# A transformer block with a routed feed-forward layer: routing one pair sooner, whole-row scatters for the last two batches, four banks for the last outputs, weights fetched ahead, 126 expert tiles

## The chip, the cores and the metric

The kernel runs on one core of a Trainium2 chip, in one launch. The metric is device time in microseconds. The core has five engines that run their own instruction streams and meet at semaphores: PE (TensorE, matrix products and transpositions), DVE (VectorE), ACT (ScalarE), POOL (GpSimd) and SP (SyncE, which here only issues DMAs). POOL issues the indirect DMAs, by which each of 128 rows goes to an address of its own.

## The reference

Eight batches of 512 tokens of width 128 pass through one block with two halves.

```
mod = (silu(c) @ wmod)            # six rows of 128 per batch: shift, scale, gate, twice
h = layernorm(x) * (1 + ca) + sa
x = x + ga * attention_1(h)       # 16 heads of 8, random-feature attention with running state
h = layernorm(x) * (1 + cb) + sb
xn = rmsnorm(h, gamma1)
q, k, v = xn @ q_w + q_b, ...     # 16 heads of 64, rotary positions on q and k
attn_out = causal_softmax(q k / 8) v @ o_w + o_b + xn
an = rmsnorm(attn_out, gamma2)
aff = softmax(an @ router_w + router_b)           # 31 experts
topv, topi = top_k(aff, 3)
routed = sum over the 3 experts of topv * (gelu(an @ w1_e + b1_e) @ w2_e + b2_e)
shared = gelu(an @ sh_w1 + sh_b1) @ sh_w2 + sh_b2
x = x + gb * (shared + routed + an + attn_out)
```

The kernel computes only the three chosen experts of each token. A token is sent as a row (128 numbers of `an`, the gate, the number of its slot) to its expert's region in DRAM, and the experts work on tiles of 128 such rows. An expert with n rows takes ceil(n / 128) tiles. 4096 tokens send 12,288 rows, so whatever the routing there are at most (12288 + 31 x 127) / 128 = 126 tiles.

## The kernel before

**Stages.** First the modulation rows and the first layer norm, where a loop over batches (`normalise` in `make_h`, on DVE) makes h; then the first attention; then the second norm, a loop over pairs of batches (`normalise` with two batches), whose results are transposed into `slab_x`. Then the pair loop; then the last routing; then the expert loop; then the gathering of the results and the stores.

**The pair loop.** A unit u of 64 is one pair of heads in one batch (8 pairs to a batch). In each unit PE projects q and k for unit u + 2, computes the scores of unit u in four row blocks (t = 0 to 3), transposes the probabilities (`turn`), makes the context product of unit u - 1 and one output product (`output`), 5 units behind. DVE takes the rows' minima, rotates, casts, scales the context and adds the output into `ao_all` (`add_output`). ACT takes exponentials (`exp_p(u, t)`), copies the transposed probabilities out (`save_pt`) and q and k (`save_raw`). POOL adds and subtracts parts; SP swaps halves of q and k by DMA. The order on each engine is written out by hand.

**Routing inside the loop.** When all 8 outputs of a batch b are added, its routing starts, one piece in each unit. `T_SQUARE, T_AN, ...` are the units, counted from 8 b, of: the squares and root (ACT, `t_squares`), the normalised rows (DVE, `make_an`), their transposition (PE, `turn_an`, copied out by ACT, `save_an`; POOL's `add_an` adds the rows to `ao_all`), logits, exponentials, affinities, the choice of three, the ranks within an expert (PE), the destinations (DVE). Then POOL scatters: `send(b, k)`, one k per unit, puts gate and slot of choice k beside the rows in `t_rows` and issues four indirect DMAs of 128 rows each. Because the three choices share the rows' buffer, each k waits until the scatters of the one before have landed. Batches alternate between two buffers; `t_squares(b)`, which writes its squares into the buffer of b - 2, waits for that batch's scatters.

**The end of the loop.** Outputs 59 to 63 all use PSUM bank 1, so each waits for the addition of the one before. After a barrier (`b_done`) the rest of the routing follows without overlap with heads: scatters for k = 1 and 2 of batch 5, all of batch 6 from its logits on, all of batch 7, and the tables that tell each tile its rows and its expert (`tile_tables`, `save_tables`).

**The expert loop.** 32 steps of 4 tiles. SP fetches the four row blocks (`x_in`) and two of the weights (`w_in`) of a step, ACT issues the other two. There are four buffers (RING). SP starts only when all scatters have landed. PE transposes the rows (`turn_x`), multiplies (`up`), ACT applies gelu, PE multiplies again (`down`), DVE scales by the gate, and POOL scatters the 4 x 128 results to `y_rows`. PE turns step i + 1 before it multiplies step i.

The lines of `kernel.py` that the profile names are these: L1359 and L1364 `normalise`; L743 `exp_p`; L748 `save_pt`; L768 and L771 `t_squares`; L1105 `turn`; L561 and L565 `send`; L1568 `add_output`; L1591 `make_an`; L1642 the destinations; L462 and L464 SP's fetches; L1259 `turn_x`; L601 the scatter of results; L865 every matmul (a helper).

## Time and profile before

| | us |
|---|---|
| median of 3 runs (lowest, highest) | 1565.84 (1554.7, 1566.84) |
| the profiled execution | 1560.98 |
| its span | 1559.2 |
| PE busy | 1206.0 (77%) |
| DVE busy | 1100.0 (71%) |
| POOL busy | 888.2 (57%) |
| ACT busy | 848.2 (54%) |

The profile is of one execution. Its span reaches from the first to the last instruction. The shares are over all stages, and the stages have different limits, so the rows further on go by stage. In a row of the timeline, the bracket says how long the engine was idle before the instruction and what ended that idle time. Tiles that lie inside a larger buffer are named by the buffer: `x_in` is in `slab_q`, the transposed probabilities in `slab_v`.

### The profile page before, as it was taken

How to read it: one execution, taken by the hardware profiler on the slowest of the kernel's cores; microseconds unless marked ns; L12 is line 12 of the kernel's file. 1: busy time of each engine (PE TensorE's matmuls, PEld its weight loads, DVE VectorE, ACT ScalarE, POOL GpSimd, SP SyncE). 2: the span in 40 equal slices, each digit the busy share in tenths (PEclk: the TensorE clock that was granted, in tenths of full speed). 3: DMA queues.
4: the chain of work that ended last, by engine and by line, in shares of the span. 5: the costliest groups of instructions: out<-in, count | busy, mean ns of one | idle time of the engine just before them, and what ended most of it. 6: DMA issues, size and time to landing. Idle time of an engine off the chain costs nothing.

```text
span 1559.2 us, 31448 instructions
## 1 busy us (share of the span) xinstructions
PE 1206.0 (77%) x10372; PEld 835.3 (54%) x10372; DVE 1100.0 (71%) x2962; ACT 848.2 (54%) x2096; POOL 888.2 (57%) x726
## 2 busy tenths in 40 slices
PE   5885989999921799999999999999998851288750
PEld 2343666666621456666666666666665541266650
DVE  7764777777767587788988888898988824044335
ACT  3443444454423477787877878787787721032220
POOL 0226877787522454454584765858575524377773
PEclk7676999999965799999999999999999975599885
DMA  9999950000100222222232322323222211387746
GB/s 335 409 409 408 327 63 2 2 2 3 42 1 0 54 70 74 71 72 72 67 94 67 86 77 70 89 71 88 76 78 69 69 35 51 78 240 210 204 125 224
DMA packets 144552, 178.65 MB, mean 115 GB/s; under 512 B 23664, under 2 KB 106640, under 8 KB 144272
## 3 DMA queue, kind: packets, MB, share of 16 engines
q1 hardware_dynamic: 128016, 153.50, 32.5%
q0 software_dynamic: 7168, 14.79, 2.7%
q10 hardware_dynamic: 9216, 8.43, 1.9%
q8 instruction: 84, 1.38, 0.4%
q14 instruction: 68, 0.56, 0.1%
HBM read 59.37 MB, written 87.91 MB: 94 GB/s over the span
## 4 chain that ended last, share of the span: by engine, by line
PE 25%; DVE 16%; issue 16%; POOL 15%; SPq 10%; DMA 10%; ACT 7%; DVEq 0%; ACTq 0%; POOLq 0%
PE bank L865 16%; SPq L417 7%; POOL y_rows L601 7%; DMA slab_k<-slab_k 3%; POOL x_rows L565 3%; PE pt_banks L865 3%; DMA inv_rows<-rinv_t 3%; PE pt_banks L1105 3%; SPq L429 2%; PE bank L934 2%; PE bank L991 1%; DVE q_hl L1525 1%; DMA mod_store<-inv_rows 1%; DMA x_rows<-t_rows,dest 1%; POOL k_hl L551 1%
## 5 line engine op out<-in xcount | busy, mean ns | idle before, releaser
L545 POOL TENSOR_TENSOR slab_k<-slab_q 128x512 f32<-128x512 f32 x128 | 184.9, 1457 | 250.4 <-DVE slab_q L1520 233.9
L748 ACT ACTIVATE slab_v<-pt_banks 128x256 f32<-128x256 f32 (+3 forms) x256 | 179.7, 702 | 123.7 <-PE pt_banks L1105 123.3
L743 ACT ACTIVATE slab_q<-slab_q,low 128x128 f32<-128x128 f32 (+2 forms) x384 | 219.3, 573 | 26.4 <-DVE low L1534 25.9
L1534 DVE CUSTOM_DVE_ANT_0 slab_q<-bank,const 128x128 f32<-128x128 f32 (+2 forms) x384 | 180.0, 504 | 34.2 <-PE bank L865 33.2
L1520 DVE TENSOR_TENSOR slab_q<-slab_k,rope 128x1024 f32<-128x1024 f32 x128 | 167.5, 1328 | 25.1 <-DMA slab_k<-slab_k 24.9
L1105 PE MATMUL pt_banks<-const,slab_q 128*128 128x128 f32 x1024 | 154.0, 283 | 25.2 <-ACT slab_v L748 25.0
L865 PE MATMUL bank<-k_hl,q_hl 64*128 64x256 f32 (+2 forms) x1152 | 152.3, 369 | 21.1 <-DVE low L1534 11.4
L601 POOL DMA_INDIRECT y_rows<-slab_v,slab_q x128 | 124.6, 974 | 56.7 <-issue 38.7
L865 PE MATMUL bank<-slab_v,mod_store 128*64 128x512 f32 (+3 forms) x1024 | 152.0, 439 | 5.8 <-issue 5.8
L1105 PEld LDWEIGHTS pt_banks<-const,slab_q 128*128 128x128 f32 x1024 | 108.6, 141 | 84.3 <-ACT slab_v L748 51.7
L509 POOL TENSOR_SCALAR work<-work,small 128x512 f32<-128x512 f32 x64 | 127.7, 1996 | 44.3 <-ACT work L665 40.9
L865 PE MATMUL bank<-x_hl,w_hl 128*128 128x512 f32 x384 | 123.2, 431 | 3.0 <-POOL x_hl L538 3.0
L865 PEld LDWEIGHTS bank<-k_hl,q_hl 64*128 64x128 f32 x1152 | 89.0, 186 | 61.8 <-issue 26.0
L565 POOL DMA_INDIRECT x_rows<-t_rows,dest x96 | 102.0, 1063 | 30.2 <-issue 22.0
L865 PEld LDWEIGHTS bank<-slab_v,mod_store 128*64 128x64 f32 x1024 | 69.7, 136 | 89.1 <-issue 77.7
L855 ACT ACTIVATE slab_k<-bank,w_in 128x128 f32<-128x128 f32 x128 | 36.6, 368 | 142.2 <-PE bank L865 141.3
L511 POOL TENSOR_SCALAR kf<-kf 128x512 f32<-128x512 f32 x64 | 95.2, 1487 | 19.7 <-ACT kf L665 15.4
L551 POOL TENSOR_TENSOR q_hl<-slab_k,q_hl 128x512 fp32r<-128x512 f32 x64 | 90.5, 1414 | 23.3 <-DVE q_hl L1525 23.3
L756 ACT ACTIVATE slab_k<-bank,cols 128x512 f32<-128x512 f32 x128 | 87.3, 682 | 26.9 <-DVE slab_q L1520 22.5
L1439 DVE TENSOR_TENSOR sq_qkn<-pt_banks,const 128x512 f32<-128x512 f32 x128 | 82.1, 682 | 17.2 <-PE pt_banks L865 17.2
L1754 DVE COPY slab_k<-bank 128x512 f32<-128x512 f32 x32 | 22.1, 690 | 99.9 <-PE bank L1259 97.5
L865 PE MATMUL pt_banks<-work,kf 64*128 64x128 f32 x1024 | 76.3, 290 | 9.1 <-POOL work L509 8.6
(279 smaller groups left out, 2677.3 us busy)
## 6 DMA issues: line engine op xcount, KB each, us to landing
x_rows<-slab_x SPq DMA_DIRECT2D x5, 13000.0 KB, 80.4
slab_k<-slab_k SPq DMA_DIRECT2D x512, 64.0 KB
mod_store<-inv_rows SPq DMA_DIRECT2D x128, 128.0 KB
slab_q<-x_rows SPq DMA_DIRECT2D x128, 65.0 KB
w_in<-w_rows ACTq DMA_DIRECT2D x64, 128.5 KB
w_in<-w_rows SPq DMA_DIRECT2D x64, 128.5 KB
w_rows<-in_w SPq DMA_DIRECT2D x2, 2048.0 KB, 56.2
picks<-y_rows SPq DMA_DIRECT2D x4, 768.0 KB, 4.8
```

The lines of the kernel that those rows point to most:

```text
L417: sp.dma_start(raw[32 * k:32 * k + 32, 2 * which + 1, :], raw[32 * (k ^ 1):32 * (k ^ 1) + 32, 2 * which, :]).then_inc((q_swapped, k_swappe ...
L509: nc.gpsimd.tensor_scalar(qf[:, s % HALF, c], qf[:, s % HALF, c], EXP_LOW, wfeat, ALU.max, ALU.mult).then_inc(qw_ready, 1)
L545: nc.gpsimd.tensor_tensor((q_rot, k_rot)[which][:, u % 2, :], part[:, 2 * which, :], part[:, 2 * which + 1, :], ALU.add).then_inc((q_ready ...
L551: nc.gpsimd.tensor_tensor(hl[:, 1].bitcast(F32R), (q_rot, k_rot)[which][:, u % 2, :], hl[:, 0], ALU.subtract).then_inc(qk_lo, 1)
L565: nc.gpsimd.indirect_dma_start(x_rows, bass.IndirectOffsetOnAxis(dest[:, b % 2, at:at + 1], 0), t_rows[:, b % 2, t, :], None).then_inc(sen ...
L601: nc.gpsimd.indirect_dma_start(y_rows, bass.IndirectOffsetOnAxis(slot_id[:, r, t:t + 1].bitcast(U32), 0), y_sb[:, r, t, :], None).then_inc ...
L743: nc.scalar.activation(pr, pr, ACT.Exp, bias=low[:, t, h:h + 1], scale=-1.0, accum_out=rsum[:, u % 2, t, h:h + 1]).then_inc(p_exp, 1)
L748: nc.scalar.activation(pt[:, :, 0:t + 1, t * P:(t + 1) * P], pt_banks[:, :, 0:(t + 1) * P].rearrange("p h (k q) -> p h k q", q=P), ACT.Cop ...
L865: return nc.tensor.matmul(o, l, r, start=start, stop=stop, **kw)
L1105: m = nc.tensor.transpose(bank[5 + h][:, k * P:(k + 1) * P], prob[t][:, h, k * P:(k + 1) * P], ident)
L1520: v.tensor_tensor(part[:, k, :], raw[:, k, :], rope[:], ALU.mult).then_inc((q_part, k_part)[which], 1)
L1534: v.tensor_tensor_reduce(out=prob[t][:, h, :], in0=bank[3 + h][:, score_cols(t)], in1=mask_b[:, SEQ - n:SEQ], scale=1.0, scalar=3e38, op0= ...
```

## The change

1. `normalise` makes h in two passes of `scalar_tensor_tensor` for each block of 128 tokens: (x - mean) * scale row, then (that) * rstd + shift row. Before it was one `tensor_scalar` for each block and two `tensor_tensor` for each batch.
2. The routing of a batch runs one unit sooner: the squares stay in unit 13, but between the second and third exponential of it instead of at its end, and the normalised rows are made in the same unit. So the logits of batch 6 and one more scatter group of batch 5 fall into the loop.
3. Batches 6 and 7 get a buffer of their own, `rows_end`, with a full copy of the row for each of the three choices; ACT writes the copies. POOL then issues 12 scatters for each without waiting in between. The squares of batch 7 go into that buffer and no longer wait for batch 5's scatters.
4. Output 59 comes before the last context product, and outputs 60 to 63 go to banks 3, 4, 0 and 1.
5. SP fetches its half of the weights of the first four steps before it waits for the scatters.
6. 126 tiles instead of 128: the last step has two.

```diff
+USED = (ROWS * TOPK + NR * (P - 1)) // P
...
+        rows_end = sb("rows_end", [P, 2, TB, TOPK, ROW])
+        dest_end = sb("dest_end", [P, TB * TOPK], U32)
...
-        T_SQUARE, T_AN, T_TURN, T_LOGIT, T_EXP, T_SOFT, T_PICK, T_CHOOSE, T_RANK, T_SEND = (13, 14, 15, 16, 17, 18, 19, 20, 21, 22)
+        T_SQUARE, T_AN, T_TURN, T_LOGIT, T_EXP, T_SOFT, T_PICK, T_CHOOSE, T_RANK, T_SEND = (13, 13, 14, 15, 16, 17, 18, 19, 20, 21)
...
@@ SP
-            for par in range(2):
-                sp.wait_ge(sent[par], SENT * NB // 2)
...
+            for i in range(RING):
+                sp.load(sp_rows[0:STEP // 2], row_tab[0:1, i * STEP:i * STEP + STEP // 2])
+                for t in range(STEP // 2):
+                    fetch_half(i, t)
...
+                if i == 0:
+                    for par in range(2):
+                        sp.wait_ge(sent[par], SENT * NB // 2)
+                for t in range(tiles_in(i)):
...
@@ POOL, after the loop
-            for b in range(NB):
+            for b in range(NB - 2):
                 for k in range(TOPK):
                     if b * PAIR + T_SEND + k + 1 >= UNITS:
                         send(b, k)
-                if b * PAIR + T_TURN + 1 >= UNITS:
-                    add_an(b)
+            for b in (NB - 2, NB - 1):
+                pool.wait_ge(copied3, b - NB + 3)
+                to = dest_end[:] if b == NB - 1 else dest[:, b % 2]
+                pool.wait_ge(dest_ready, b + 1)
+                for n in range(TB * TOPK):
+                    nc.gpsimd.indirect_dma_start(x_rows, bass.IndirectOffsetOnAxis(to[:, n:n + 1], 0),
+                                                 rows_end[:, b % 2, n // TOPK, n % TOPK, :], None).then_inc(sent[b % 2], 16)
+            add_an(NB - 1, rows_end[:, 1, :, 0, 0:D])
...
@@ ACT
-                if b >= 2:
+                if 2 <= b < NB - 1:
                     act.wait_ge(sent[b % 2], SENT * (b // 2))
...
+                if batch_at(u, T_SQUARE) is not None:
+                    t_squares(batch_at(u, T_SQUARE), t_rows[:, batch_at(u, T_SQUARE) % 2, :, 0:D])
                 exp_p(u, 2)
...
-            t_squares(NB - 1)
+            def copy_rows(b, first, an):
+
+                act.wait_ge(an_ready, b + 1)
+                nc.scalar.activation(rows_end[:, b % 2, :, first:TOPK, 0:D], an.unsqueeze(2).to_broadcast([P, TB, TOPK - first, D]),
+                                     ACT.Copy).then_inc(copied3, 1)
+
             gate_exp(NB - 2)
+            t_squares(NB - 1, rows_end[:, 1, :, 0, 0:D])
+            copy_rows(NB - 2, 0, t_rows[:, 0, :, 0:D])
             save_an(NB - 1)
+            copy_rows(NB - 1, 1, rows_end[:, 1, :, 0, 0:D])
             gate_exp(NB - 1)
...
@@ PE
-                if o:
+                if o < UNITS - 4:
                     pe.wait_ge(o_added, o)
...
+            output(UNITS - 5)
             context(UNITS - 1)
-            for o in range(UNITS - 5, UNITS):
-                output(o)
+            pe.wait_ge(s_min, 8 * UNITS)
+            pe.wait_ge(lg_read, NB - 1)
+            for i in range(4):
+                if i == 3:
+                    pe.wait_ge(o_added, UNITS - 4)
+                output(UNITS - 4 + i, bank[(3, 4, 0, 1)[i]])
...
@@ DVE, normalise
                 for t in range(tiles):
-                    m = v.tensor_scalar(hrow[:, t, :], one(x_all, g * tiles + t), mean(t), rstd(t), ALU.subtract, ALU.mult)
+                    m = v.scalar_tensor_tensor(hrow[:, t, :], one(x_all, g * tiles + t), mean(t), row(t, scale1), ALU.subtract, ALU.mult)
                 link(m, chain, count)
-                for k, op in ((scale1, ALU.mult), (shift, ALU.add)):
-                    for b in range(batches):
-                        h = hrow[:, b * TB:(b + 1) * TB]
-                        m = v.tensor_tensor(h, h, mod_all[:, bass.ds(g * batches + b, 1), k, :].to_broadcast([P, TB, D]), op)
-                    if k == scale1:
-                        link(m, chain, count + 1)
+                for t in range(tiles):
+                    m = v.scalar_tensor_tensor(hrow[:, t, :], hrow[:, t, :], rstd(t), row(t, shift), ALU.mult, ALU.add)
                 return m
...
@@ DVE, choose, for batches 6 and 7
+                if b >= NB - 2:
+                    v.tensor_copy(rows_end[:, b % 2, :, :, D], top8[:, :, 0:TOPK])
+                    v.tensor_scalar(rows_end[:, b % 2, :, :, D + 1], ids.rearrange("p k t -> p t k"), float(b * TB * P * TOPK), None, ALU.add)
+                    return
...
@@ DVE, after the loop
             b6 = NB - 2
-            logit_bias(b6, bank[2])
-            make_an(b6 + 1)
+            make_an(b6 + 1, rows_end[:, 1, :, 0, 0:D])
             affinities(b6)
```

Everywhere else in the expert loop `for t in range(STEP)` becomes `for t in range(tiles_in(i))` on SP, ACT, PE and POOL.

## Rows read from the trace of the kernel before

**Rows 1.** The page, its first line.

```profile
span 1559.2 us, 31448 instructions
```

**Rows 2.** Busy time by stage (us; x instructions; granted clock, 1.00 is full; DMA share; GB/s): stretch by stretch.

```profile
502.00:1275.00 773.00, 705.40 (x4996) 482.89 (x4995) 629.60 (x1831) 580.41 (x1509) 447.24 (x351) 0.98 0.27 72
...
1275.00:1345.00 70.00, 6.08 (x40) 5.09 (x40) 17.80 (x90) 6.84 (x16) 35.01 (x42) 0.52 0.15 48
...
1362.00:1526.00 164.00, 119.27 (x775) 100.60 (x774) 63.32 (x144) 43.53 (x138) 124.64 (x128) 0.88 0.64 187
```

**Rows 3.** The chain of waits, from 1264 to 1275 us (start, us, what).

```profile
1264.94 0.69 DVE ctx_t L1562
...
1265.97 1.14 PE bank L865 x8
...
1267.57 2.06 PE bank L865 x8
...
1274.49 0.29 DVE ao_all L1568
```

**Rows 4.** Busy time in stretches of 2 us, at the last outputs.

```profile
1264.00:1266.00 2.00, 0.30 (x4) 0.13 (x2) 0.88 (x2) 0.00 (x0) 0.00 (x0) 1.00 0.05 13
...
1268.00:1270.00 2.00, 1.62 (x8) 1.32 (x7) 0.29 (x1) 0.00 (x0) 0.00 (x0) 0.50 0.00 0
```

**Rows 5.** ACT's timeline (start, us, instruction, idle before), batch 7's squares.

```profile
1289.23 0.31 ACT L768 ACTIVATE t_rows<-ao_all 128x128 f32<-128x128 f32 x1 [28.53 <-DMA x_rows<-t_rows,dest]
...
1290.52 1.28 ACT L771 ACT_TABLE_LOAD   x1
...
1291.82 0.30 ACT L771 ACTIVATE t_ms<-t_ms,small 128x4 f32<-128x4 f32 x1
```

**Rows 6.** DVE's timeline, batch 7's normalisation, batch 6's destinations, the tables' last instruction.

```profile
1292.15 0.18 DVE L1589 RECIPROCAL t_ms<-t_ms 128x4 f32<-128x4 f32 x1 [15.23 <-ACT t_ms L771]
...
1302.53 0.17 DVE L1642 CAST dest<-slab_v 128x12 uint32<-128x12 f32 x1
...
1313.66 0.29 DVE L1722 SCALAR_TENSOR_TENSOR dump_f<-keep_f,dump_f 128x128 f32<-128x128 f32 x1
```

**Rows 7.** POOL's timeline, scatters of batches 5, 6 and 7.

```profile
1282.18 0.19 POOL L561 COPY t_rows<-gate_id 128x8 f32<-128x8 f32 x1 [1.59 <-DMA x_rows<-t_rows,dest]
...
1303.24 1.04 POOL L565 DMA_INDIRECT x_rows<-t_rows,dest  x1 [0.28 <-POOL t_rows L561]
...
1341.94 0.96 POOL L565 DMA_INDIRECT x_rows<-t_rows,dest  x1 [0.30 <-issue]
```

**Rows 8.** The timeline from 1345 us: SP's fetches, the second transposition group, the first y scatter.

```profile
1345.08 0.35 SPq L462 DMA_DIRECT2D slab_q<-x_rows  x1
...
1347.30 1.71 SPq L462 DMA_DIRECT2D slab_q<-x_rows  x3
...
1354.61 1.12 PE L1259 MATMUL bank<-const,slab_q 128*128 128x128 f32 x4 [3.33 <-DMA slab_q<-x_rows]
...
1362.12 0.98 POOL L601 DMA_INDIRECT y_rows<-slab_v,slab_q  x1 [18.01 <-DVE slab_v L1768]
```

**Rows 9.** The y scatters' line (duration min/median/max in ns, first and last start).

```profile
L601 POOL DMA_INDIRECT y_rows<-slab_v,slab_q x128: 954/959/1452, 1362.1 to 1524.5; - x128
```

**Rows 10.** DVE and POOL in the second normalisation's loop.

```profile
462.12 3.97 DVE L1359 TENSOR_SCALAR work<-x_all,mv,std 128x128 f32 x8 [0.46 <-DVE sq_qkn L1507]
...
466.26 1.29 DVE L1364 TENSOR_TENSOR work<-work,mod_store 128x512 f32<-128x512 f32 x2 [0.17 <-DVE work L1359]
...
461.87 2.35 POOL L531 TENSOR_TENSOR ao_all<-sq_qkn,rows 128x1024 f32 x1 [10.88 <-DVE sq_qkn L1507]
```

**Rows 11.** Groups of instructions by line, same loop: xcount, busy us, mean ns.

```profile
L1359 DVE TENSOR_SCALAR work<-x_all,mv,std 128x128 f32 x32 | 18.5, 647 | 1.6 <-DVE sq_qkn L1507 1.3 <-DVE std L1495 0.3
```

**Rows 12.** PE's timeline, waits for ACT in pair 61 and at its end.

```profile
1232.14 0.66 PE L1105 MATMUL pt_banks<-const,mod_store 128*128 128x128 f32 x4 [0.23 <-ACT slab_v L748]
...
1237.66 1.09 PE L1105 MATMUL pt_banks<-const,slab_q 128*128 128x128 f32 x8 [2.39 <-ACT slab_v L748]
```

More of the change, by code:

```diff
@@ L57 @@
 RING = 4
-assert ROWS * TOPK // P + NR <= TILES and X_ROWS >= NR * ROWS + P
+USED = (ROWS * TOPK + NR * (P - 1)) // P
+assert USED <= TILES and X_ROWS >= NR * ROWS + P
 BIG = 1e30
@@ L599, in _ @@
                 pool.wait_ge(id_ready, i + 1)
-                for t in range(STEP):
+                for t in range(tiles_in(i)):
                     nc.gpsimd.indirect_dma_start(y_rows, bass.IndirectOffsetOnAxis(slot_id[:, r, t:t + 1].bitcast(U32), 0),
@@ L718, in _ @@
             with act.Fori(0, NB // 2) as g:
[L719 removed]
+                act.wait_ge(a3_dve, g * A3D + 4)
                 for t in range(TT):
@@ L839, in fetch_w @@
                 act.load(act_rows, row_tab[0:1, i * STEP + STEP // 2:(i + 1) * STEP])
-                for t in range(STEP // 2, STEP):
+                for t in range(STEP // 2, tiles_in(i)):
                     row = act.snap(act_rows[t - STEP // 2], min_val=0, max_val=NR * ROWS)
@@ L853, in _ @@
                     act.wait_ge(down_done, i - 1)
-                for t in range(STEP):
+                for t in range(tiles_in(i)):
                     m = nc.scalar.activation(hid[:, i % 2, t * P:(t + 1) * P], bank[2 + i % 2][:, t * P:(t + 1) * P], ACT.Gelu,
@@ L1126, in context, with output @@
                 m.then_inc(c_done, 1)
-            def output(o):
+            def output(o, to=bank[1]):
                 g, t = divmod(o, TB)
@@ L1217, in _ @@
             b6 = NB - 2
-            logits(b6, bank[2])
-            turn_an(b6 + 1, bank[1])
+            turn_an(b6 + 1, bank[1], rows_end[:, 1, :, 0, 0:D])
             ranks(b6, bank[3])
@@ L1257, in turn_x @@
                     pe.wait_ge(tab_saved, 2)
-                for t in range(STEP):
+                for t in range(tiles_in(i)):
                     m = nc.tensor.transpose(bank[i % 2][:, t * P:(t + 1) * P], x_in[:, i % RING, t, 0:D], ident)
@@ L1265, in up @@
                     pe.wait_ge(hid_ready, i - 1)
-                for t in range(STEP):
+                for t in range(tiles_in(i)):
                     m = mm(bank[2 + i % 2][:, t * P:(t + 1) * P], w_in[:, i % RING, t, 0:P], x_t[:, i % 2, t * P:(t + 1) * P])
@@ L1273, in down @@
                     pe.wait_ge(y_scaled, i - 1)
-                for t in range(STEP):
+                for t in range(tiles_in(i)):
                     m = mm(bank[4 + i % 2][:, t * P:(t + 1) * P], hid[:, i % 2, t * P:(t + 1) * P], w_in[:, i % RING, t, P:2 * P])
@@ L1567, in add_output @@
                 d = ao_all[:, g // 2 * TB + t, :]
-                v.tensor_tensor(d, d, bank[1][:, 0:P], ALU.add).then_inc(o_added, 1)
+                v.tensor_tensor(d, d, at[:, 0:P], ALU.add).then_inc(o_added, 1)
             step = count_from(1)
@@ L1684, in _ @@
             save_inverse(UNITS - 1)
+            add_output(UNITS - 5)
             scale_context(UNITS - 1)
-            for o in range(UNITS - 5, UNITS):
-                add_output(o)
+            for i in range(4):
+                add_output(UNITS - 4 + i, bank[(3, 4, 0, 1)[i]])
             phase_end(dve, b_done)
```

51 lines of the change are left out of this document (27 added, 24 removed).

## The prediction

> **What bounds the kernel now.** I read the page first, then the busy times by stage, then the chain of waits and the engines' timelines where the stages meet. The span is 1559.2 us [rows 1]. The pair loop (64 head pairs, 502 to 1275 us) takes 773 us with PE busy for 705 of them; the stretch from its end to the first expert tile (1275 to 1345 us) takes 70 us in which no engine is busy for more than half; the expert loop (1362 to 1526 us) takes 164 us with POOL busy for 125 [rows 2]. In the middle stretch the thing to see is who waits for whom: ACT does not begin the squares of the last batch until 14.4 us after the pair loop has ended, because they overwrite the buffer from which batch 5's scatters still read [rows 5]; DVE's last routing chain waits for them [rows 6]; and POOL scatters 32 times in groups of four, with a wait for landing between the groups of a batch [rows 7].
>
> I call the end of the pair loop T0; it is 1274.78 us now, when the last output is added [rows 3].
>
> **Part 1, outputs in four banks.** Now output 60, and then 61 to 63, each wait for the addition of the one before, from 1265.97 to 1274.78 us. The first group of 8 matmuls takes 1.14 us, the next 2.06 [rows 3], because the granted clock has fallen from 1.00 to 0.50 in between [rows 4]: 2.4 to 1.2 GHz. After: the four groups follow each other, and output 59 is moved ahead of the last context product. It takes 1.14 us of PE there, in a gap where PE waits for ACT. At full clock the four take 4 x 1.14 + 0.3 = 4.9 us, at half clock throughout 4 x 2.06 + 0.3 = 8.5, against 9.15 now, counted from the end of the context scaling. PE is nearly idle just before [rows 4], and the new order makes that lull longer, so I take one group fast and the others mostly slow: 6.5 us, a gain of **2.5** (bounds 0.5 and 4.2).
>
> **Part 2, the chain behind T0.** ACT after: the exponential of batch 6 (0.3 us; its logits now lie in the loop), then the squares, the table load and the root, which take from 1289.23 to 1292.12, 2.9 us [rows 5]. So DVE starts the last normalisation at T0 + 3.35, now T0 + 17.4 [rows 6]. From there to batch 6's destinations it needs 10.55 us, waits inside included, and to the finished tile tables 21.8 us [rows 6]; nothing in that order changes but the removed logit bias. Batch 6's destinations stand at T0 + 13.9.
> POOL: the last group of batch 5 is one instead of two; a group takes 5.5 us, so it ends at T0 + 5.8, hidden. ACT's two row copies are new: twelve and eight tiles of 128x128. Bound by the 0.31 us of one such ACT instruction [rows 5] they take at most 3.7 and 2.5 us, done by T0 + 10.2; the first is wanted at T0 + 13.9, the second 15 us later. Covered; without that cover at most 6.2 us. The new table load for the last exponential lies in ACT's idle time.
> Then 24 scatters in a row. A scatter runs for 0.96 us and the next starts 0.30 later [rows 7]; with the 1.28 us from start to start of the y scatters [rows 8, 9] I take 1.275. The first starts at T0 + 14.1, the last at T0 + 14.1 + 23 x 1.275 = T0 + 43.4. From the last scatter's start to SP's first row fetch it is 1345.08 - 1341.94 = 3.14 us [rows 7, 8]: T0 + 46.5 against T0 + 70.3. Gain **23.8** (24.5 if landing is quicker; 20 if DVE and the scatters, which now overlap longer, hold each other: the scatter at 1303.24, with DVE busy beside it, took 1.04 instead of 0.96 [rows 7]). The second batch's destinations are ready long before its scatters' turn, and the addition of the normalised rows moves behind all scatters, beside their landing.
>
> **Part 3, weights ahead.** SP issues eight weight fetches at T0 + 25 (tables finished), 0.55 us each, done issuing by T0 + 30 and so hidden. They leave the stretch from SP's first row fetch to the first y scatter, now 17.04 us [rows 8]. Step 1's rows were behind four weight fetches: 4 x 0.55 = 2.2 us; the queues are emptier too, for which I add 0.5. PE's second transposition group is what ends last there: it waited 3.33 us for rows [rows 8]. Gain **2.7** (bounds 0 and 3.3).
>
> **Part 4, 126 tiles.** The y scatters run back to back: from 1362.12 to 1524.5 us for 128 of them, 1.28 us each [rows 8, 9]. Two fewer: gain **2.5**, with next to no doubt, since the wait behind them is for the last scatter. Later stages are untouched.
>
> **Part 5, normalisation.** Eight TENSOR_SCALARs and four 128x512 products and sums become sixteen SCALAR_TENSOR_TENSORs of 128x128 per loop turn. The eight and the four take 3.97 and 2 x 1.29 us plus links. The form that comes in is already there: 32 of it run at a mean of 345 ns [rows 11], overlapping to about 0.27 each. The first of the eight is held until POOL's 2.35 us addition is over [rows 10]; a two-input form has no reason to be let in earlier. From there on it is 4.8 us now and 15 x 0.27 + 0.35 = 4.4 after: **1.6** for four turns (0 to 2.5). In the first stage PE sets the pace; the two normalisations ahead of it may give **0.3** (0.9 lost to 1.3 gained, as POOL adds beside them).
> The Trainium skill ("SBUF — State Buffer", section "SBUF: two separate sides") says that a VectorE instruction in a two-port mode or with two SBUF inputs, and GpSimd, shut each other out for a whole instruction. By that rule the sixteen two-input instructions are exposed to POOL as the old ones were; the trace agrees with it in the held first instruction, and it leaves 1.6.
>
> **Part 6, routing a pair sooner.** Most of it shifts equal work by one pair. What differs is ACT: the squares (1.3 us), the load for the root, the root and the load back for the next exponential, 1.3 + 1.28 + 0.3 + 1.28 = 4.2 us, stood at the end of a pair, where ACT waits for PE anyway; now they stand between a pair's second and third exponential. In [rows 12] PE waits 0.23 us for ACT in the place where the new block would fall, and 2.39 where the old one falls, the longest of the seven such waits. After: the third exponential is 4.2 us later, PE finds its transposed copy 3.5 to 4 us late and the old wait gone. That is 1 to 2 us more waiting for PE per batch, PE is 91% busy [rows 2], and some of it comes back later in the pair. I take 1.0 for each of 7 batches: a **loss of 7** (bounds: gain 2, if the old wait was the worse; loss 13).
> The Trainium skill ("ScalarE: Activation LUTs", section "Table sets: the hidden batching unit") gives about 2.7 us for a table load. The trace disagrees with it: 1.28 [rows 5]. By the page the block would be 7.0 us instead of 4.2, an estimate, and the sum some 20 us worse for it.
>
> **The new waits.** DVE now waits for ACT's root in the pair in which ACT computes it; behind that wait stand the next pair's score minima, and PE waits for those. ACT's root is ready some 2 us before DVE comes to it, so it costs nothing; if ACT falls behind by more, it is part of the bound of 13. POOL waits for ACT's copies; behind it stand the scatters and, through them, SP: covered as above. SP's wait for the scatters moves behind the weight fetches and holds only the row fetches. PE's waits before output 60 are for minima taken and logits read before the last context product: nothing.
>
> **Sum.** -2.5 - 23.8 - 2.7 - 2.5 - 1.9 + 7 = -26.4 us. From the span of 1559.2: 1532.8; what lies around it was 1.8 us (1560.98 less 1559.2): 1534.6, so **1535**. The profiled execution lies 4.9 us under the median of the three runs (1565.84) and 6.3 over the lowest; I leave the forecast on it and give the range room for that.
>
> **The rivals.**
> A: the squares in mid pair cost their whole length. If nothing comes back in the pair loop, PE and ACT being tied by in-order waits, a batch costs 4.2 us, where the present wait was worth about 1: +3.2 x 7 = 22 instead of 7, so 1550. For it: PE has hardly any slack. Against: PE's present waits of at most 2.39 us [rows 12] are all that is left of the same 4.2 us. Chance 0.12.
> B, slower: the 24 scatters do not run ahead of their landing. Today at most four are in flight to x_rows before a wait. If POOL's queue took no more than that, each of the rest would cost issue and landing, about 2.6 us: 14 + 24 x 2.6 + 3 = T0 + 79 instead of T0 + 46.5, 33 us worse, 1568: slower than the profiled execution by 7 us. It decides from a pitch of 2.4 us on. Against: the 128 y scatters, of the same kind and size, run at 1.28 us without a wait for landing [rows 9]. Chance 0.03.
> C: the earlier routing frees more than it costs. If squares in mid pair fall where ACT has room, the 7 us become a gain of 2 and, with the outputs at full clock, the time is 1524. Chance 0.1.
>
> **Numbers.** The forecast's own case has 0.75. 1% of the median is 15.7 us, about what a measurement of this kernel can tell from no change, so "faster" means below 1550. The unknowns in the worse direction (loop +6, clock +2, landing +4, the runs' median +5) do not all fall together: 1549 is the upper end; the better ends (C, shorter landing) give 1521. Faster 0.88 (forecast, C, and part of A), same 0.09, slower 0.03.
>
> **What would show it.** T0 + 3.4 for the last normalisation and T0 + 14 for the first of the new scatters; 24 scatters at 1.28 us; SP's first row fetch near T0 + 46; the four outputs in 5 to 8.5 us; 14 to 15 us from row fetch to first y scatter; PE waits of 3.5 to 4 us behind the copy of a pair's second block in seven pairs, and a pair loop longer by about 7 us. A pitch over 2 us or a loop 20 us longer would make the prediction wrong.

## The result, and the profile after

The changed kernel takes 1555.55 us (median of 20 runs, 1543.54 to 1572.55), the kernel before 1566.77 in the same rounds. The ratio is 0.9927, with a 95% interval of 0.9902 to 0.9952: 11 us, where the forecast of 1535 lay 32 under the same median. A second measurement gave 0.9908. The forecast range of 1521 to 1549 does not hold the time.

The first lines of the page after:

```profile
span 1541.7 us, 31443 instructions
...
PE 1208.6 (78%) x10362; PEld 838.2 (54%) x10362; DVE 1100.8 (71%) x2994; ACT 849.2 (55%) x2096; POOL 888.2 (58%) x718
```

The span is 17.5 us shorter than [rows 1], more than the 11 us of the runs: this profiled execution, at 1543.54 us, is the fastest of the 20. Both profiles lie low in their distributions, so the ratio comes from the runs and the places from the profiles.

Busy time by stage after (columns as in [rows 2]): pair loop, last routing, expert loop.

```profile
508.00:1287.00 779.00, 708.46 (x4985) 485.56 (x4984) 633.62 (x1835) 577.63 (x1506) 454.09 (x356) 0.97 0.27 72
1287.00:1332.00 45.00, 5.11 (x32) 4.26 (x32) 16.59 (x84) 8.76 (x18) 28.58 (x30) 0.52 0.29 92
1346.00:1508.00 162.00, 118.09 (x767) 100.25 (x766) 63.66 (x145) 42.77 (x136) 123.24 (x126) 0.88 0.65 186
```

The middle stretch went from 70 to 45 us and POOL is now busy for 28.6 of them; it is a line of scatters. The expert loop is two tiles shorter. The pair loop went the other way.

The chain of waits after, from the last context scaling to the start of batch 7's normalisation (answers [rows 3, 5, 6]):

```profile
1279.92 0.70 DVE ctx_t L1597
...
1280.86 5.45 PE bank L896 x32
...
1286.34 0.29 DVE ao_all L1603
...
1286.92 1.26 ACT rows_end L791 x8
...
1288.20 1.28 ACT L794
...
1289.82 0.19 DVE t_ms L1624
```

The four outputs are one block of 5.45 us. T0 is 1286.63, and the last normalisation starts at T0 + 3.2, where it stood at T0 + 17.4.

POOL's timeline after (answers [rows 7]):

```profile
1300.51 0.97 POOL L615 DMA_INDIRECT x_rows<-rows_end,dest  x1 [8.02 <-DVE dest L1681]
1301.78 0.97 POOL L615 DMA_INDIRECT x_rows<-rows_end,dest  x1 [0.30 <-issue]
...
1329.83 0.97 POOL L615 DMA_INDIRECT x_rows<-rows_end,dest_end  x1 [0.31 <-issue]
...
1346.42 0.99 POOL L624 DMA_INDIRECT y_rows<-slab_v,slab_q  x1 [14.42 <-DVE slab_v L1807]
```

The first new scatter starts at T0 + 13.9 and the last at T0 + 43.2: 23 steps in 29.32 us, 1.275 each, with nothing but issue between them. The first result scatter starts 14.07 us after SP's first row fetch; PE's wait for the second group of rows is 2.44 us instead of 3.33 [rows 8].

The timeline of SP and PE after, first row fetch and second transposition group:

```profile
1332.35 3.71 SPq L479 DMA_DIRECT2D slab_q<-x_rows  x6
...
1339.64 1.12 PE L1294 MATMUL bank<-const,slab_q 128*128 128x128 f32 x4 [2.44 <-DMA slab_q<-x_rows]
```

The groups of instructions by line after, the result scatters (answers [rows 9]; busy us, mean ns, idle before):

```profile
L624 POOL DMA_INDIRECT y_rows<-slab_v,slab_q x126 | 123.2, 978 | 52.5 <-issue 37.5 <-DVE slab_v L1807 15.0
```

**Where it went.** By far the largest loss is in the pair loop, from the first context scaling to the last. Here that stretch before, as a row of busy times:

```profile
545.26:1264.94 719.68, 668.17 (x4825) 456.82 (x4821) 605.04 (x1773) 560.39 (x1462) 426.09 (x337) 1.00 0.28 75
```

And after:

```profile
541.68:1279.92 738.24, 678.17 (x4833) 464.42 (x4829) 609.93 (x1777) 560.49 (x1462) 435.88 (x343) 0.99 0.27 73
```

The loop is 18.6 us longer. The row splits that in two: PE is busy 10.0 us longer with the same matmuls (eight more, the logits of batch 6), and idle (span less busy) for 60.1 us instead of 51.5. ACT is busy just as long. Both halves are seen where the squares stand. ACT's timeline after, pair 61:

```profile
1243.39 1.28 ACT L794 ACT_TABLE_LOAD   x1
1244.69 0.30 ACT L794 ACTIVATE t_ms<-t_ms,small 128x4 f32<-128x4 f32 x1
1245.00 1.28 ACT L766 ACT_TABLE_LOAD   x1
1246.30 0.62 ACT L766 ACTIVATE slab_q<-slab_q,low 128x384 f32<-128x384 f32 x1
...
1247.51 0.36 ACT L771 ACTIVATE slab_v<-pt_banks 128x256 f32<-128x256 f32 x1
```

PE's timeline after, the same place (answers [rows 12]):

```profile
1243.45 0.44 PE L1136 MATMUL pt_banks<-const,slab_q 128*128 128x128 f32 x2
1247.92 1.11 PE L1136 MATMUL pt_banks<-const,mod_store 128*128 128x128 f32 x4 [4.03 <-ACT slab_v L771]
1248.83 1.91 PE L896 MATMUL bank<-wo,ctx_t 128*128 128x128 f32 x8
```

And the busy times there (PE, PEld, DVE, ACT, POOL, granted clock):

```profile
1242.00:1244.00 2.00, 1.89 (x16) 0.98 (x12) 1.97 (x4) 1.98 (x10) 1.64 (x3) 1.00 0.01 2
1244.00:1246.00 2.00, 0.00 (x0) 0.00 (x0) 1.46 (x5) 1.97 (x3) 2.00 (x2) 1.00 0.58 174
...
1248.00:1250.00 2.00, 2.00 (x10) 2.00 (x11) 0.33 (x2) 1.50 (x4) 1.39 (x3) 0.50 0.54 137
```

PE finishes at 1243.9 and waits for the copy of the first block, which ACT can only make after both table loads and two exponentials. Behind the wait the granted clock is 0.50, the lower level of 1.2 GHz, and the output product takes 1.91 us where the same group takes 1.06 at full clock. In the seven pairs with squares the longest wait was 1.44 to 1.69 us in six and 2.39 in one before (11.8 in sum), and is 3.10 to 4.03 after (23.9 in sum). Behind five of the seven the clock fell to 0.50 for 3.0 to 3.4 us.

### The profile page after: what moved, and what is told of

It is laid out like the page before. It is cut to its first block, busy times and chain, and to the rows that moved or that the text cites. A ratio compares the mean times of both kernels' runs of the same rounds, so it can differ in the third digit from the quotient of the medians.

```text
span 1541.7 us, 31443 instructions
## 1 busy us (share of the span) xinstructions
PE 1208.6 (78%) x10362; PEld 838.2 (54%) x10362; DVE 1100.8 (71%) x2994; ACT 849.2 (55%) x2096; POOL 888.2 (58%) x718
## 3 DMA queue, kind: packets, MB, share of 16 engines
q8 instruction: 84, 1.38, 0.4%
## 4 chain that ended last, share of the span: by engine, by line
PE 30%; DVE 18%; issue 13%; DMA 10%; POOL 10%; SPq 10%; ACT 9%; DVEq 0%; ACTq 0%; POOLq 0%
PE bank L896 18%; SPq L424 7%; POOL y_rows L624 6%; PE pt_banks L1136 4%; PE pt_banks L896 3%; DMA inv_rows<-rinv_t 3%; DMA slab_k<-slab_k 3%; SPq L436 2%; DMA mod_store<-inv_rows 2%; DVE slab_q L1555 2%; PE bank L965 1%; POOL x_rows L615 1%; PE bank L1022 1%; ACT slab_v L771 1%; DVE sq_qkn L1474 1%
## 5 line engine op out<-in xcount | busy, mean ns | idle before, releaser
L562 POOL TENSOR_TENSOR slab_k<-slab_q 128x512 f32<-128x512 f32 x128 | 192.4, 1517 | 256.7 <-DVE slab_q L1555 240.6
L1555 DVE TENSOR_TENSOR slab_q<-slab_k,rope 128x1024 f32<-128x1024 f32 x128 | 166.2, 1321 | 18.9 <-DMA slab_k<-slab_k 18.4
L582 POOL DMA_INDIRECT x_rows<-t_rows,dest x72 | 75.3, 1046 | 21.7 <-issue 16.5
```

The lines of the kernel that those rows point to most:

```text
L562: nc.gpsimd.tensor_tensor((q_rot, k_rot)[which][:, u % 2, :], part[:, 2 * which, :], part[:, 2 * which + 1, :], ALU.add).then_inc((q_ready ...
L1555: v.tensor_tensor(part[:, k, :], raw[:, k, :], rope[:], ALU.mult).then_inc((q_part, k_part)[which], 1)
```

## The experiments

All ratios are to the kernel before, from five rounds. The first four kernels shared a chip, the next four another, the last three a third. "Loop" is the stretch from first to last context scaling of the one profiled execution. "The units at the squares" are, for each of the seven batches b, the two units between the starts of context scalings 8 b + 12 and 8 b + 14 (counted from 1, b from 0), in which the squares and PE's long wait lie.

**1. The position alone, on the kernel before.**

```diff
@@ ACT, kernel before
                 exp_p(u, 1)
                 ...
+                if batch_at(u, T_SQUARE) is not None:
+                    t_squares(batch_at(u, T_SQUARE))
                 exp_p(u, 2)
                 ...
                 exp_p(u, 3, (1,))
-                if batch_at(u, T_SQUARE) is not None:
-                    t_squares(batch_at(u, T_SQUARE))
```

> The kernel before, with only the squares and the root moved from the end of their unit to between its second and third exponential; nothing is routed sooner. Theory P (the place of the block on ACT is what lengthened the pair loop from 719.7 to 738.2 us): the loop takes 736 to 740 us from the first to the last scaled context, units that follow the squares 14.5 us instead of 12.1, PE waits about 4 us for the copy of the second probability block, and the time rises by 17 to 19 us (ratio 1.011 to 1.012). Theory S (the shift of the routing by one unit lengthened the loop, through scatters, ranks and normalised rows that meet other work): the loop stays within 2 us of 719.7 and the ratio is 1.000.

Measured: 1.0120 (1.0078 to 1.0161), 19 us slower by an exchange of two places in ACT's program. The loop by the row of busy times:

```profile
550.54:1298.10 747.56, 685.09 (x4820) 469.65 (x4817) 604.84 (x1773) 561.17 (x1462) 429.30 (x337) 0.97 0.27 72
```

PE's timeline at the last squares:

```profile
1265.66 1.11 PE L1105 MATMUL pt_banks<-const,mod_store 128*128 128x128 f32 x4 [3.66 <-ACT slab_v L748]
1266.57 1.91 PE L865 MATMUL bank<-wo,ctx_t 128*128 128x128 f32 x8
```

The loss is there without any earlier routing: PE idle for 62.5 us (+11.0), busy for 16.9 longer. That is 27.9 us in a profile that was the slowest of its six runs. The clock fell behind all seven waits (2.77 to 3.66 us).

**2. The changed kernel with the pair loop's old schedule.** Squares at the unit's end, and every later piece of the routing one unit later (T_AN to T_SEND from 14 to 22); all else as in the change.

```diff
-        T_SQUARE, T_AN, T_TURN, ... = (13, 13, 14, 15, 16, 17, 18, 19, 20, 21)
+        T_SQUARE, T_AN, T_TURN, ... = (13, 14, 15, 16, 17, 18, 19, 20, 21, 22)
```

> The changed kernel with the pair loop's routing as before: squares at the end of their unit, everything behind one unit later, the logits of batch 6 and one more scatter group of batch 5 after the loop; all else as changed. Theories P and S both give a loop of 718 to 722 us. The end: the last normalisation starts at 3.1 us after the last output, the first scatter of batch 6 waits for the two groups of batch 5, some 14 us after it, so that the stretch to the first row fetch is 45.7 to 47 us, as in the changed kernel. Time 18 us under the changed kernel, ratio to before 0.975 to 0.982. If routing a pair sooner had shortened the end by more than the scatters of new memory did, that stretch would be over 50 us and the ratio over 0.985.

Measured: 0.9750 (0.9705 to 0.9796), median 1522.84 us. This beats both kernels. Its loop:

```profile
539.46:1253.65 714.19, 668.44 (x4825) 457.63 (x4821) 602.76 (x1774) 558.50 (x1462) 433.69 (x337) 1.00 0.28 75
```

PE's busy time is that of before within 0.3 us. From T0 to SP's first row fetch it takes 45.93 us, against 45.72 in the changed kernel: in the end the earlier routing gains 0.2 us.

**3. No table loads.** The root is left out of the computation (Identity in its place; the trace shows no load around it).

```diff
-                nc.scalar.activation(t_ms[:], t_ms[:], ACT.Sqrt, bias=eps_col, scale=1.0 / D)
+                nc.scalar.activation(t_ms[:], t_ms[:], ACT.Identity, bias=eps_col, scale=1.0 / D)
```

> The changed kernel, where ACT's root is replaced by a function of the same table as the exponential (the root is left out of the computation), so that no table is loaded around it: the block in mid unit is 1.6 us instead of 4.2. Theory P: PE's wait falls from 4.0 to about 1.4 us, the units after the squares take 11.7 to 12.2 us instead of 14.5, the loop 720 to 724 us; the last routing chain is 1.3 us shorter too; time 16 to 20 us under the changed kernel. Theory S: the loop stays at 736 us or more, and only the end gives 1.3 us.

Measured: 0.9768 (0.9723 to 0.9813). PE's wait in pair 61:

```profile
1244.16 0.66 PE L1136 MATMUL pt_banks<-const,mod_store 128*128 128x128 f32 x4 [1.41 <-ACT slab_v L771]
```

With the two loads gone from the same place the waits are 0.45 to 1.41 us, and the clock stays at 1.00 in all seven. The loads, 2.57 of the block's 4.2 us, make it harmful.

**4. The changed kernel again.**

> The changed kernel once more, for the spread between profiles. If its gain of 17.4 us in the profiled executions is the true one, the ratio is 0.989; if the 0.9927 of the twenty runs is, it is 0.990 to 0.995. The loop takes 738 us within 3.

Measured: 0.9908 (0.9871 to 0.9944). Its profile is a warning about single profiles:

```profile
544.92:1295.55 750.63, 680.69 (x4833) 465.76 (x4829) 615.32 (x1776) 562.14 (x1462) 434.64 (x343) 0.98 0.27 72
```

The same code took 12.4 us longer in the loop than in the first profile. Here the clock fell behind six of the seven waits, once for over 5 us. Only 2.5 of the 12.4 us are busy time of PE. The other 9.9 are idle time, nearly all of it away from the squares (40.4 us against 31.0); why is not shown.

**5. PE kept busy in the wait.** 28 transpositions of a constant in the seven units, into a free part of a bank; nobody reads them.

```diff
                 turn(u, 0)
+                if batch_at(u, T_SQUARE) is not None:
+                    pe.wait_ge(k_saved, min(u + 3, UNITS))
+                    pe.wait_ge(o_added, u - 5)
+                    for _ in range(28):
+                        nc.tensor.transpose(bank[1][:, 3 * P:4 * P], ident, ident)
                 routing(u)
```

> The changed kernel; in each of the seven units with squares PE makes 28 extra transpositions of the identity (3.8 us at full clock, result unused) in the place where it otherwise waits 3.1 to 4.1 us for the copy of the second probability block. Theory K (part of the price is the clock: behind waits of 3 us and more the granted clock was 0.50 and the output group took up to 1.92 instead of 1.06 us): the output group behind takes 1.06 us in all seven, the units after the squares 13.2 to 13.7 us instead of 14.5 to 15.0, the loop 8 to 10 us shorter than the changed kernel's 738 to 751 us. Theory W (only the wait itself costs): those units stay at 14.5 us or more, the time unchanged or a little longer.

Measured: 0.9797 (0.9759 to 0.9835). PE's timeline at the same squares, then the loop:

```profile
1242.54 3.22 PE L1238 MATMUL bank<-const 128*128 128x128 f32 x28
1246.96 0.66 PE L1136 MATMUL pt_banks<-const,mod_store 128*128 128x128 f32 x4 [1.20 <-ACT slab_v L771]
1247.45 1.06 PE L896 MATMUL bank<-wo,ctx_t 128*128 128x128 f32 x8
```

```profile
547.61:1277.34 729.73, 691.56 (x5029) 479.38 (x5025) 609.50 (x1776) 560.37 (x1462) 438.54 (x343) 1.00 0.28 74
```

ACT's block and its position are untouched, and PE resumes 5.8 us after the first square as before; but the output group takes 1.06 us in all seven. Less the fillers (7 x 3.22 = 22.5 us) PE is busy for 669.0 us, the value of before, while its idle time, fillers counted in, is 60.7: that of the change. So the busy half of the loss is the clock. In the runs it is 0.9797 against 0.9927 and 0.9908.

**6. Squares late in the unit, routing still sooner.**

```diff
-                if batch_at(u, T_SQUARE) is not None:
-                    t_squares(...)
                 exp_p(u, 2)
                 ...
+                if batch_at(u, T_SQUARE) is not None:
+                    t_squares(...)
                 exp_p(u, 3, (1,))
```

> The changed kernel, routing one unit sooner, but the squares and the root stand before the second head's exponential of block 3 instead of before block 2's. Theory P, refined: the price of the same 4.2 us on ACT depends on how much work PE has queued that needs nothing of ACT: here the output product, the scores of the next unit and the transposition of block 2, some 3 us, as at the end of the unit. So PE waits 1.4 to 2.4 us, the clock stays at 1.00, the units after the squares take 12.0 to 12.5 us, DVE waits about 1 us for the root, the loop is 716 to 724 us, and the time equals that of the changed kernel with the old loop (ratio 0.973 to 0.980). Theory S (the routing one unit sooner has a price of its own): the ratio stays over 0.983.

Measured: 0.9868 (0.9825 to 0.9911), a miss. ACT's timeline shows why:

```profile
1247.28 1.28 ACT L794 ACT_TABLE_LOAD   x1
1248.58 0.30 ACT L794 ACTIVATE t_ms<-t_ms,small 128x4 f32<-128x4 f32 x1
1248.89 1.28 ACT L766 ACT_TABLE_LOAD   x1
1250.18 0.72 ACT L766 ACTIVATE slab_q<-slab_q,low 128x512 f32<-128x512 f32 x1
...
1250.90 0.79 ACT L771 ACTIVATE slab_v<-pt_banks 128x768 f32<-128x768 f32 x1
```

PE waits 3.73 us for that last copy (3.0 to 3.7 in the seven), and the clock fell behind five of them. What I had overlooked: in the kernel before the squares come behind the pair's last exponential, and the next thing in ACT's program is a copy, which needs no load. It falls between the root and the load back, and lets PE go. With one exponential behind the squares instead, the copy stands behind both loads. DVE waited for the root as well here, 1.05 to 1.98 us in each of the seven.

**7. The root on DVE.** The kernel of experiment 2, with the root by a bit shift and three Newton steps on 128x4 in place of ACT's.

```diff
-                nc.scalar.activation(t_ms[:], t_ms[:], ACT.Sqrt, ...).then_inc(t_rms, 1)
...
-                link(v.reciprocal(t_ms[:], t_ms[:]), t_dve, next(step))
+                link(v.tensor_scalar(mean, y, 1.0 / D, 1e-5, ALU.mult, ALU.add), t_dve, next(step))
+                ...
+                for _ in range(3):
+                    link(v.scalar_tensor_tensor(w, y, -0.5, y, ALU.mult, ALU.mult), t_dve, next(step))
+                    link(v.tensor_tensor(w, w, mean, ALU.mult), t_dve, next(step))
+                    link(v.scalar_tensor_tensor(y, w, 1.5, y, ALU.add, ALU.mult), t_dve, next(step))
```

> The changed kernel with the old loop schedule, and the root computed on DVE (a shifted estimate and three Newton steps, 12 small instructions of about 0.2 us in place of one reciprocal), so that ACT loads no table for it. If ACT's two loads are what the end-of-unit position still costs, the units after the squares take 11.2 to 11.6 us instead of 12.3, the loop is 5 to 8 us shorter than 714 to 720, the end 0.6 us longer, and the ratio is 0.970 to 0.974. If DVE's 2.2 us more are in the way in the unit after, half of it or all is lost: 0.975 to 0.978.

Measured: 0.9774 (0.9735 to 0.9814), no better than experiment 2. The unit behind the squares falls from 12.2 us (mean, experiment 2) to 11.4, but the one after it rises from 11.2 to 13.0. There PE waits for DVE instead, in six batches 0.71 to 1.40 us for the addition of an output, in the last:

```profile
1265.45 0.27 PE L1144 MATMUL bank<-const,rinv 128*8 128x128 f32 x1 [2.11 <-DVE rinv L1578]
```

**8. The small parts undone**, on the kernel of experiment 2: outputs in one bank and in the old order, weights fetched behind the wait, 128 tiles.

```diff
-USED = (ROWS * TOPK + NR * (P - 1)) // P
+USED = TILES
...
-                output(UNITS - 4 + i, bank[(3, 4, 0, 1)[i]])
+                output(UNITS - 4 + i)
...
-            for i in range(RING):
-                sp.load(sp_rows[0:STEP // 2], row_tab[0:1, i * STEP:i * STEP + STEP // 2])
-                for t in range(STEP // 2):
-                    fetch_half(i, t)
```

> The changed kernel with the old loop schedule; undone as well are the four banks, the weights ahead and the 126 tiles. Each shows in its own stage: from the last scaled context to the last output 9.1 to 9.9 us instead of 5.1 to 6.7; from the first row fetch to the first y scatter 17 us instead of 14.0; from the first to the last y scatter 161.5 to 162.4 us instead of 158.7 to 160.4. In all 9 us over the kernel with the old loop schedule alone: ratio about 0.981 against 0.975. If these parts only shift waits, the later stages take it back and the ratio stays at 0.975.

Measured: 0.9792 (0.9746 to 0.9839). Against experiment 2 the last outputs take 9.69 us instead of 5.08, row fetch to first result scatter 17.19 instead of 13.97, and the result scatters 161.67 instead of 158.71: 10.8 us in the profile, 6.6 in the ratio, whose intervals overlap. Single profiles differ in these stages too: row fetch to first result scatter takes 15.38 us in experiment 11, whose code is that of experiment 2.

**9. The copy between the loads.** The change as it is, with one exchange in the seven units.

```diff
                 if batch_at(u, T_SQUARE) is not None:
                     t_squares(...)
-                exp_p(u, 2)
-                save_pt(u, 0)
+                    save_pt(u, 0)
+                    exp_p(u, 2)
+                else:
+                    exp_p(u, 2)
+                    save_pt(u, 0)
```

> The changed kernel with one exchange on ACT in the seven units with squares: the copy of the transposed block that PE waits for (4.03 us in the profile of the changed kernel) comes before the third exponential, so it stands between the root and the table load that leads back to the exponential, as in the kernel before, where the block is cut in two by such a copy. Theory O (order): what PE sees is the piece of ACT's block up to the next copy, not its position in the unit nor the routing's schedule. Then the wait falls from 3.1 to 4.0 us to about 1.3 to 2.0 (squares from 1242.11, root to 1244.99, copy 0.4, against the end of PE's work at 1243.89), the granted clock stays at 1.00 behind it, the unit behind the squares takes 12.0 to 12.8 us instead of 14.5, and the ratio to before is 0.974 to 0.982. Rival S (schedule): making the rows in the same unit as the squares is what costs (DVE waits for the root); then the exchange changes little and the ratio stays at 0.986 to 0.992.

Measured: 0.9801 (0.9754 to 0.9848), inside the range of theory O. ACT's order is now load, root, copy, load:

```profile
1241.23 0.30 ACT L794 ACTIVATE t_ms<-t_ms,small 128x4 f32<-128x4 f32 x1
1241.43 0.37 ACT L771 ACTIVATE slab_v<-pt_banks 128x256 f32<-128x256 f32 x1
1241.82 1.28 ACT L766 ACT_TABLE_LOAD   x1
```

PE's timeline there:

```profile
1241.85 0.66 PE L1139 MATMUL pt_banks<-const,mod_store 128*128 128x128 f32 x4 [1.69 <-ACT slab_v L771]
1242.34 1.06 PE L899 MATMUL bank<-wo,ctx_t 128*128 128x128 f32 x8
1245.66 0.87 PE L1139 MATMUL pt_banks<-const,slab_q 128*128 128x128 f32 x6 [1.47 <-ACT slab_v L771]
```

The loop by the row of busy times:

```profile
544.23:1274.98 730.75, 670.68 (x4833) 456.54 (x4829) 612.58 (x1777) 560.66 (x1462) 432.33 (x343) 1.00 0.28 74
```

The wait is cut in two, and neither piece lets the clock fall; PE's busy time fell by 7.5 us. PE's idle time over the loop is 60.1 us, the same as in the first profile of the change, but this equality is chance: the second profile of the change has 69.9. Where the exchange acts, waiting was won back. The units at the squares, summed, in the change and here:

```profile
sum 181.52, PE 152.50 PEld 104.87 DVE 142.89 ACT 140.34 POOL 111.78; mean PE 21.79 PEld 14.98 DVE 20.41 ACT 20.05 POOL 15.97
```

```profile
sum 168.66, PE 145.67 PEld 98.66 DVE 142.04 ACT 140.70 POOL 109.43; mean PE 20.81 PEld 14.09 DVE 20.29 ACT 20.10 POOL 15.63
```

PE is idle there for 29.0 us in the change (29.6 in experiment 4) and for 23.0 here; in the kernel before it is 21.6, with the old schedule 19.4 (experiment 2) and 18.5 (experiment 11). So theory O holds for the clock and for most of the waiting, not for all of it.

**10. Squares last, rows still in the same unit.**

```diff
-                if batch_at(u, T_SQUARE) is not None:
-                    t_squares(...)
                 exp_p(u, 2)
                 ...
                 exp_p(u, 3, (1,))
+                if batch_at(u, T_SQUARE) is not None:
+                    t_squares(...)
```

> The changed kernel with the squares and the root at the end of the unit, where the kernel before has them (behind the last exponential, so that a copy stands between the root and the load back), but the rows are still made in that same unit, a unit sooner than before. Theory O: PE's wait is again 1.4 to 2.4 us, the clock stays, ratio 0.974 to 0.980, the same as with the whole old schedule (0.975). Rival S: DVE, which makes the rows at the end of the same unit, now waits for the root, and the next unit's minima wait behind it; the unit behind the squares takes 13.5 us or more and the ratio is over 0.984. Between the two, DVE's wait for the root is a cost of its own: 2 us in seven units would be 0.984.

Measured: 0.9861 (0.9808 to 0.9913). PE's waits at the squares are the old ones, 1.60 to 1.70 and 2.31 us, but DVE now waits for the root at the unit's end, with the next pair's minima behind it:

```profile
1235.14 0.18 DVE L1624 RECIPROCAL t_ms<-t_ms 128x4 f32<-128x4 f32 x1 [2.72 <-ACT t_ms L794]
```

These waits sum to 14.9 us over the seven batches in the loop, where the change has none. The unit behind the squares takes 13.4 us in the mean, and PE is idle for 26.4 us in the units at the squares, against 19.4 and 18.5 with the old schedule. Rival S is right here: making the rows in the unit of the squares has a price of its own when the squares come last.

**11. The kernel of experiment 2 again**, on the chip of 9 and 10.

> The changed kernel with the pair loop's schedule of before (squares at the unit's end, rows a unit later), run again beside the two others. Measured earlier at 0.975. Every theory expects 0.975 within 0.004; it is the mark for the other two of this call: under theory O they come within 0.006 of it.

Measured: 0.9727 (0.9677 to 0.9777), median 1524.34. The loop by the row of busy times:

```profile
537.90:1260.27 722.37, 671.50 (x4825) 460.48 (x4821) 605.70 (x1773) 559.68 (x1462) 430.35 (x337) 0.99 0.28 75
```

PE idle: 50.9 us. With experiment 2 (45.7) this stands against 60.1 and 69.9 for the two profiles of the change. Experiment 9 lies 0.0074 above this ratio and experiment 10 0.0134, where theory O allowed 0.006.

## Why the prediction was wrong

**Parts 1 to 5 held.** Sizes forecast and found in the profile: outputs 2.5 and 3.1; the chain behind T0 23.8 and 24.6; weights ahead 2.7 and 3.0; 126 tiles 2.5 and 2.0; the second stage's normalisation 1.6 and 1.9 (from the first stage's last residual to the last normed row 60.92 us became 59.04). In the second norm's loop the first eight of the new form were held for 3.97 us beside POOL's addition, as the old ones were [rows 10]:

```profile
458.86 3.97 DVE L1398 SCALAR_TENSOR_TENSOR work<-x_all,mv,mod_store 128x128 f32 x8 [0.57 <-DVE sq_qkn L1542]
```

The mean of 345 ns from which part 5 priced the new form is that of this row of the kernel before (groups by line, 447 to 502 us):

```profile
L1507 DVE SCALAR_TENSOR_TENSOR sq_qkn<-work,ms,rows 128x128 f32<-128x128 f32 x32 | 8.8, 345 | 0.8 <-DVE ms L1503 0.8
```

Two of these sizes were partly luck of the profile. The last outputs take 4.4 to 4.5 us from the end of the context scaling in the five profiles in which the clock stays at full there and 5.8 to 6.0 in the five in which it falls; my 6.5 came from a mixture. Weights ahead leave 13.3 to 16.0 us from row fetch to first result scatter in ten profiles, against 16.9 to 17.2 in the three without them: a gain between 1 and 4 us.

T0 + 3.2, T0 + 13.9, a pitch of 1.275 and T0 + 45.7 for the first row fetch were forecast as 3.4, 14.1, 1.275 and 46.5. Rival B is refuted by the pitch. That these parts are worth what the sum says is shown by experiments 2 and 11: with the old loop schedule they give 0.9750 and 0.9727, 39 to 43 us of 1567, where the sum without part 6 said 33.4. Of what they give more, 2.3 us are in the outputs, where the clock stayed at full in experiment 2 (4.39 us from the end of the context scaling, my 4.9 at full clock), and 1.2 in the result scatters (158.71 us against 162.40); the rest is within what profiles of one kernel differ by.

**The step that failed is part 6: "I take 1.0 for each of 7 batches: a loss of 7."** The profile gives 18.6 us (2.7 per batch), the runs more: 0.9917, the mean of the change's two ratios, less 0.9739, the mean of experiments 2 and 11, is 0.0178, 28 us or 4 per batch, with interval ends of about 5 us either way. The bound of 13 did not hold it. The mechanism of the wait was seen right: PE finds the copy "3.5 to 4 us late" (3.1 to 4.0), "1 to 2 us more waiting per batch" ((23.9 - 11.8) / 7 = 1.7). What the sum left out is the clock, a second cost of the same waits:

- *The waiting* was sized about right where it arises. The longest waits grew by 12.1 us in sum, but PE's idle time in the units at the squares by 7.4 (from 21.6 to 29.0) and, in the second profile, by 8.0: "some of it comes back later in the pair" holds for some two fifths of it. Over the whole loop the idle time grew by 8.5 in the one profile and by 18.4 in the other; the difference lies away from the squares, in two profiles of one kernel, and its cause is not shown. At the unit's end the block is cheaper: a copy that PE needs stands in the middle of it, and PE waits 1.44 to 1.69 us there in six batches, where in most units without squares it waits 0.20 to 0.21 us. That is how the timelines read; experiment 9, which puts a copy into the middle of the block in its new place, is the nearest test of it.
- *The clock* is the term that was put at nothing. I used it for the last outputs in part 1, from [rows 3, 4], and not for the seven new waits. Half clock for 3.4 us adds 1.7 us of busy time. Summed over the granted clock in each microsecond behind the waits, the five drops of the change's profile are worth 8.1 us, against 10.0 more busy. A sixth drop in this loop (1175.75 to 1179.16 us) lies away from the squares, behind a wait of 1.37 us for DVE; with it the drops are worth 9.8 us, counted where PE is busy. In experiment 1 the seven are worth 16.1, and with two more away from the squares all nine are worth 19.4, against 16.9 more busy. Experiments 5 and 9 take the drops at the squares away in two ways and both recover 0.012 (18 to 19 us in the runs, with interval ends of 6 to 8 us either way). Their loops are 8.5 and 7.5 us shorter than in the first profile of the change and 21 and 20 shorter than in the second, so the runs' value lies between; the first profile was the fastest of its 20 runs. Without the drops the two are 9 to 10 us behind the old schedule in the runs, near the 7 of the sum.

The Trainium skill ("TensorE: Matmul & The Clock Gate", section "HAM oscillation — how this bites in real kernels") describes a kernel in which each round's wait lowers the clock and every next piece starts slow. The traces here agree (the output product took 1.38 to 1.92 instead of 1.06 us in five of seven pairs), in an engine that is busy for 92% of the loop.

Rival A ("nothing comes back", +22, 1550) was the nearest and had a chance of 0.12. It named the waits and not the clock. Rival C is refuted: the loop grew, and moving the routing earlier gains 0.2 us behind T0. The range failed in the main because its worse bound for part 6 was a bound on waiting alone.

A smaller miss is the base. I left the forecast on a profiled execution of 1560.98 us and the kernel's median over 20 runs is 1566.77: 5.8 of the 20.6 us.

**What stays open.** Experiment 9 is still 12 us behind experiment 11 (the intervals just overlap). In the profiles it is 8.4 us of loop, 6.2 of them in the units at the squares (168.7 against 162.5 us, idle 23.0 against 18.5), but which of the two causes it has, the squares' place or the rows' unit, is not shown; experiment 1 speaks for the place (11.0 us more idle, with the rows a unit later). The combination of squares in mid pair, a copy between the loads and rows a unit later was not tried.

## What to carry to other kernels

When a block is moved on an engine that feeds the busiest one, list what the busiest engine waits for and count what stands in front of that item now; a block that a needed copy divides costs less than the same block in front of it. Price the longer wait together with what it does to the clock of TensorE: behind the squares, waits of up to 1.7 us brought no drop here, waits from 2.8 us on mostly one. And when a change bundles several parts, run it with the doubtful one undone: here that version is 1.8% faster than the bundle.

## What the runs showed of the hardware

- In a loop in which PE is busy for 92% of the time, the granted clock fell behind most of its longer waits. The longest waits at the squares of seven pairs in thirteen profiles: up to 1.7 us the clock fell behind none of 58, at 2.3 to 2.4 us behind 4 of 5, from 2.8 to 4.1 us behind 23 of 28. A wait's length doesn't settle it alone: behind 3.20 us it stayed at 1.00, behind 3.19 and 3.21 it fell to 0.50. Nine more drops in these loops lie away from the waits at the squares; the longest wait of PE next to them was 1.0 to 1.4 us in four, 1.9 to 2.2 us in five. A drop lasted 3 us or more.
- Twenty-eight small transpositions that nobody reads, put into the wait, kept the clock at full and made the changed kernel 1.2% faster.
- Executions of one kernel differ by as much as the effect sought: the loop took 738.2 and 750.6 us in two profiles of the same code. The clock fell six times in each (five and six times at the squares), once for twice as long in the second; that explains at most 2.5 of the 12.4 us.
- 24 indirect DMAs of 128 rows in a row held a pitch of 1.275 us (0.97 and 0.30 between), and 126 later one of 1.28 us, with none waiting for landing.
